# Score ring of three places in mid-tile, the fourth for the side work of tile n-1

### What does this kernel compute?

```python
def _L1_attn_ref(x, w_in, b_in, w_out, b_out):       # h = 16 heads, d = 8 each
    x_proj = (x @ w_in.T + b_in).reshape(b, l, h, -1)
    q, k, v = jnp.split(x_proj, 3, axis=-1)
    att = jax.nn.softmax(jnp.einsum('blhd,bmhd->blmh', q, k) * scale, axis=2)
    opt = jnp.einsum('blmh,blhd->blhd', att, v).reshape(b, l, d)   # v of the query itself
    return opt @ w_out.T + b_out
def _L1_ffn_ref(x, Wr, br, W1, b1, W2, b2):          # one expert for all tokens
    top1 = jnp.argmax(jnp.einsum('bh,he->be', x.mean(axis=1), Wr) + br, axis=-1)
    h = jax.nn.relu(jnp.einsum('bnh,bhf->bnf', x, W1[top1]) + b1[top1][:, None, :])
    return jnp.einsum('bnf,bfh->bnh', h, W2[top1]) + b2[top1][:, None, :]
# x = x + _L1_attn_ref(layernorm(x), ...) + _L1_ffn_ref(layernorm(x), ...)
```

### What does the change do?

In the middle of a tile (halves 4 to 27) the halves go round three places only; the first and the last four use all four. The fourth place (banks 6 and 7) then holds all the side work of tile n-1: hidden layer, replicated factors, expert's output and attention output. Expert and attention output are summed in one PSUM group, so that VectorE makes one addition into x per tile instead of three. The expert's hidden bias is no longer added by ScalarE per partition, but by a matmul of one row with ones, so one Relu covers two chunks. Side matmuls are issued one at a time behind a score half. The last tile's side work follows its last half.

```diff
@@ -23,19 +23,30 @@
 
 
 
-NS, BUFS = 2, 4
-OTHERS = {14: "A", 20: "C", 26: "B", 32: "D"}
+NS = 2
 HALVES = [(h, s) for s in range(NS) for h in range(H1)]
 NC = len(HALVES)
-TURNS = list(HALVES)
-for _p in sorted(OTHERS):
-    TURNS.insert(_p, OTHERS[_p])
-AT = {v: k for k, v in OTHERS.items()}
-
-FIRST_OTHERS = {18: "A", 22: "B", 28: "C", 32: "D"}
-FIRST_TURNS = list(HALVES)
-for _p in sorted(FIRST_OTHERS):
-    FIRST_TURNS.insert(_p, FIRST_OTHERS[_p])
+
+
+def slot_of(p):
+
+    return p % 4 if p < 4 or p >= NC - 4 else (p - 4) % 3
+
+
+def last_user(p):
+
+    for q in range(p - 1, p - NC - 1, -1):
+        if slot_of(q % NC) == slot_of(p):
+            return q
+
+
+SIDE = 6
+HIDDEN = {7: 0, 9: 1, 11: 2, 13: 3}
+BIAS = {8: 0, 10: 1, 12: 2, 14: 3}
+RELU = {9: 0, 13: 1}
+REPLICATE, WEIGH = 16, 16
+OUT = {18: 0, 19: 1, 20: 2, 21: 3}
+ATTN_OUT, FINISH = 22, 23
 
 EARLY = 10
 EXPERTS, FF = 8, 512
@@ -85,7 +96,7 @@
         bin_nat = sb("bin_nat", [1, 3 * C])
         bin_row = sb("bin_row", [1, 3, D1, H1])
         outb = sb("outb", [P, 3, C])
-        c1T = sb("c1T", [P, FC])
+        b1_row = sb("b1_row", [1, FF])
         wr_s = sb("wr_s", [C, EXPERTS])
         br_s = sb("br_s", [1, EXPERTS])
         gate = sb("gate", [1, 3, EXPERTS])
@@ -187,7 +198,7 @@
         q_in = [sem("q_in0"), sem("q_in1")]
         l_scores, l_max, l_slots = sem("l_scores"), sem("l_max"), sem("l_slots")
         mn_ready, h_ready = sem("mn_ready"), sem("h_ready")
-        biased, ffn_done, ffn_added = sem("biased"), sem("ffn_done"), sem("ffn_added")
+        biased = sem("biased")
         h_done, comb, comb_e, f_done, opt_ready, o_done, o_ready, stored = (
             sem("h_done"), sem("comb"), sem("comb_e"), sem("f_done"), sem("opt_ready"), sem("o_done"),
             sem("o_ready"), sem("stored"))
@@ -309,7 +320,7 @@
             read_keys(T - 1, 1, kst_tail)
             sp_.wait_ge(kv_done, T)
             sp_.dma_start(w1e, W1[bass.ds(e, 1)].rearrange("e c f -> (e c) f")).then_inc(exp_in, 16)
-            sp_.dma_start(c1T[:], b1[bass.ds(e, 1), :].rearrange("e (p f) -> p (e f)", f=FC)).then_inc(exp_in, 16)
+            sp_.dma_start(b1_row[:], b1[bass.ds(e, 1), :]).then_inc(exp_in, 16)
             write_queries(T - 1, 1)
             sp_.dma_start(w2e, W2[bass.ds(e, 1)].rearrange("e (p f) c -> p (e f) c", f=FC)).then_inc(exp2_in, 16)
             sp_.dma_start(outb[:, 1, :], b2[bass.ds(e, 1), :].broadcast_to([P, C])).then_inc(exp2_in, 16)
...
@@ -662,31 +673,25 @@
                 act.wait_ge(comb, t * 5 + 1)
                 act.activation(fT[:, 2, :], fT[:, 1, :], ACT.Exp).then_inc(comb_e, 1)
 
-            def hidden(t, g):
+            def relu(t, g, x):
 
                 act.wait_ge(h_done, t * 2 + g + 1)
                 if later(t):
-                    act.wait_ge(ffn_done, t * 2)
-                b = 2 * (AT["AB"[g]] % BUFS)
-                for n in range(2):
-                    f = 2 * g + n
-                    last = act.activation(hT[:, f, :], ps[:, b, n * P:(n + 1) * P], ACT.Relu, bias=c1T[:, f:f + 1])
-                last.then_inc(h_ready, 1)
-
-            def attend(t, lagged, turns=TURNS, start=0):
-                for p, turn in enumerate(turns):
-                    if p < start:
-                        continue
-                    if isinstance(turn, tuple):
-                        exp_half(t, turn, 2 * (p % BUFS))
-                    if lagged and p == 3:
+                    act.wait_ge(o_done, t)
+                act.activation(hT[:, 2 * g:2 * g + 2, :].rearrange("p f c -> p (f c)"),
+                               ps[:, x + g, 2 * P * g:2 * P * g + 2 * P], ACT.Relu).then_inc(h_ready, 1)
+
+            for p in range(EARLY, NC):
+                exp_half(0, HALVES[p], 2 * (p % 4))
+            with act.Fori(1, T) as t:
+                for p in range(NC):
+                    exp_half(t, HALVES[p], 2 * slot_of(p))
+                    if p == 3:
                         combine_exp(t - 1)
-                    if turn in ("A", "B"):
-                        hidden(t, "AB".index(turn))
-
-            attend(0, False, FIRST_TURNS, EARLY)
-            with act.Fori(1, T) as t:
-                attend(t, True)
+                    if p in RELU:
+                        relu(t - 1, RELU[p], SIDE)
+            relu(T - 1, 0, 0)
+            relu(T - 1, 1, 0)
             combine_exp(T - 1)
 
 
...
@@ -980,53 +985,36 @@
                 dve.tensor_reduce(fT[:, 0, 0:H1], lnm[:, bass.ds(t, 1), :].rearrange("p a (h s) -> p (a h) s", s=NS),
                                   AX.X, ALU.min).then_inc(mn_ready, 1)
 
-            def weigh(t):
+            def weigh(t, x):
 
                 dve.wait_ge(f_done, t + 1)
                 if later(t):
                     dve.wait_ge(o_done, t)
-                dve.tensor_tensor(optT[:], vT[:, tok(t)], ps[:, 2 * (AT["A"] % BUFS) + 1, 0:P], ALU.mult
-                                  ).then_inc(opt_ready, 1)
-
-            def finish(t):
+                dve.tensor_tensor(optT[:], vT[:, tok(t)], ps[:, x + 1, P:2 * P], ALU.mult).then_inc(opt_ready, 1)
+
+            def finish(t, x):
 
                 dve.wait_ge(o_done, t + 1)
-                dve.wait_ge(ffn_added, (t + 1) * 2)
                 xv = x1[:, bass.ds(t, 1), :].rearrange("p a c -> p (a c)")
-                dve.tensor_tensor(xv, xv, ps[:, 2 * (AT["B"] % BUFS) + 1, 0:C], ALU.add).then_inc(o_ready, 1)
-
-            def add_ffn(t, g):
-                dve.wait_ge(ffn_done, t * 2 + g + 1)
-                if g:
-                    dve.wait_ge(ffn_added, t * 2 + 1)
-                elif not later(t):
-                    dve.wait_ge(biased, 2)
-                xv = x1[:, bass.ds(t, 1), :].rearrange("p a c -> p (a c)")
-                dve.tensor_tensor(xv, xv, ps[:, 2 * (AT["CD"[g]] % BUFS), 0:C], ALU.add).then_inc(ffn_added, 1)
-
-            def maxima(t, lagged, turns=TURNS, start=0):
-                for p, turn in enumerate(turns):
-                    if p < start:
-                        continue
-                    if isinstance(turn, tuple):
-                        max_half(t, turn, 2 * (p % BUFS))
-                    if lagged and p == 1:
+                dve.tensor_tensor(xv, xv, ps[:, x + 1, 0:C], ALU.add).then_inc(o_ready, 1)
+
+            for p in range(EARLY, NC):
+                max_half(0, HALVES[p], 2 * (p % 4))
+            dve.wait_ge(biased, 2)
+            with dve.Fori(1, T) as t:
+                for p in range(NC):
+                    max_half(t, HALVES[p], 2 * slot_of(p))
+                    if p == 1:
                         row_maxima(t - 1)
-                    if lagged and turn == "A":
-                        weigh(t - 1)
-                    if lagged and turn == "B":
-                        finish(t - 1)
-                    if turn in ("C", "D"):
-                        add_ffn(t, "CD".index(turn))
-
-            maxima(0, False, FIRST_TURNS, EARLY)
-            with dve.Fori(1, T) as t:
-                maxima(t, True)
+                    if p == WEIGH:
+                        weigh(t - 1, SIDE)
+                    if p == FINISH:
+                        finish(t - 1, SIDE)
             row_maxima(T - 1)
             dve.wait_ge(comb, (T - 1) * 5 + 3)
             dve.reciprocal(fT[:, 5, 0:H1], fT[:, 4, 0:H1]).then_inc(comb, 1)
-            weigh(T - 1)
-            finish(T - 1)
+            weigh(T - 1, 0)
+            finish(T - 1, 0)
 
 
         @block.tensor
...
@@ -1289,94 +1277,81 @@
             tiles(pe, step, 2)
 
 
-            def replicate(t):
-
-
+            def hidden(t, f, x):
+
+                pe.matmul(ps[:, x + f // 2, f * P:(f + 1) * P], w1e[:, f:FF:FC], xn1T[:, tok(t)],
+                          start=True, stop=False)
+
+            def add_bias_row(t, f, x):
+
+                last = pe.matmul(ps[:, x + f // 2, f * P:(f + 1) * P], b1_row[:, f:FF:FC], ones[0:1, :],
+                                 start=False, stop=True)
+                if f % 2:
+                    last.then_inc(h_done, 1)
+
+            def replicate(t, x):
+
+
+                pe.wait_ge(h_ready, t * 2 + 2)
                 pe.wait_ge(comb, t * 5 + 5)
-                pe.transpose(ps[:, 2 * (AT["A"] % BUFS) + 1, 0:P], frep[:], ident[:]).then_inc(f_done, 1)
-
-            def attn_out(t):
-
-                pe.wait_ge(opt_ready, t + 1)
-                pe.matmul(ps[:, 2 * (AT["B"] % BUFS) + 1, 0:C], optT[:], w_outT[:], start=True, stop=True
-                          ).then_inc(o_done, 1)
-
-            def hidden(t, g):
-
-                for n in range(2):
-                    f = 2 * g + n
-                    last = pe.matmul(ps[:, 2 * (AT["AB"[g]] % BUFS), n * P:(n + 1) * P], w1e[:, f:FF:FC],
-                                     xn1T[:, tok(t)], start=True, stop=True)
-                last.then_inc(h_done, 1)
-
-            def expert_out(t, g):
-
-                pe.wait_ge(h_ready, t * 2 + g + 1)
-                for n in range(2):
```

(114 more changed lines are left out.)

### Where does the old version spend its time?

One profiled execution on the slowest core, in us unless ns is written; L12 is line 12 of the kernel. 1 busy time (PEld: TensorE's weight loads), 2 busy tenths in 40 slices (PEclk: granted clock), 3 DMA queues, 4 the chain that ended last, 5 costly groups with the idle time before them and its releaser, 6 DMA issues.

```text
span 869.5 us, 13631 instructions
## 1 busy us (share of the span) xinstructions
PE 618.4 (71%) x3257; PEld 316.3 (36%) x3257; DVE 816.6 (94%) x1163; ACT 790.0 (91%) x1868; POOL 185.5 (21%) x242
## 2 busy tenths in 40 slices
PE   5679999999976666667666576666667666675764
PEld 4668877877853221212112121211212122121211
DVE  6769998998987999999999999999999999999996
ACT  3777877877877999999999999999999999999997
POOL 4425445445431211010101101011010101101010
PEclk9989999999995555555555555555555555555555
DMA  6000022041524100000000000000000000000000
GB/s 176 2 1 13 17 49 43 14 64 27 57 38 86 24 1 21 12 9 21 0 21 0 21 12 9 21 0 21 9 12 12 9 21 0 21 12 9 21 0 6
DMA packets 58996, 19.84 MB, mean 23 GB/s; under 512 B 48988, under 2 KB 58593, under 8 KB 58849
## 3 DMA queue, kind: packets, MB, share of 16 engines
q1 hardware_dynamic: 58976, 19.62, 11.1%
HBM read 13.84 MB, written 5.77 MB: 23 GB/s over the span
## 4 chain that ended last, share of the span: by engine, by line
ACT 44%; issue 30%; PE 12%; DVE 10%; SPq 1%; POOL 1%; DMA 1%; ACTq 1%; DVEq 0%; POOLq 0%
ACT ps L582 29%; ACT sp L564 9%; DVE lnm L860 6%; PE ps L1215 2%; PE ps L1193 2%; PE ps L1175 2%; PE ps L1163 2%; ACT xkT L673 2%; ACT pTs L479 1%; PE ps L1208 1%; DVE yTs L732 1%; PE ps L1144 1%; ACT vs L479 1%; DVE st L704 1%; ACT parts L646 1%
## 5 line engine op out<-in xcount | busy, mean ns | idle before, releaser
L860 DVE TENSOR_REDUCE lnm<-ps 128x1024 f32 (+1 forms) x512 | 586.8, 1212 | 6.0 <-PE ps L1215 5.2
L582 ACT ACTIVATE ps<-ps,lnm 128x1024 f32<-128x1024 f32 x512 | 557.7, 1092 | 5.7 <-DVE lnm L860 1.9
L1215 PE MATMUL ps<-kst,qst 48*128 48x512 bf16 x1024 | 303.2, 602 | 175.2 <-ACT ps L582 170.0
L1215 PEld LDWEIGHTS ps<-kst,qst 48*128 48x128 bf16 x1024 | 52.2, 101 | 406.1 <-ACT ps L582 376.5
L582 ACT ACTIVATION_READ_ACCUMULATOR ps<-ps,lnm (+1 forms) x512 | 102.4, 200 | 0.0
L448 POOL TENSOR_TENSOR fT<-fT,lnm 128x32 f32<-128x32 f32 x16 | 3.9, 246 | 458.3 <-ACT ps L582 458.3
L564 ACT ACTIVATE sp<-sp,z 128x128 f32<-128x128 f32 x256 | 99.0, 394 | 1.7 <-DVE z L839 1.5
L414 POOL TENSOR_TENSOR sp<-sp,z 128x512 f32<-128x512 f32 x64 | 65.3, 1041 | 120.0 <-DVE z L848 120.0
L1317 PE MATMUL ps<-xkT 128*128 128x128 f32 x128 | 39.1, 461 | 15.6 <-ACT ps L582 15.6
L564 ACT ACTIVATION_READ_ACCUMULATOR sp<-sp,z 128x1 f32 x256 | 49.6, 194 | 0.0
L350 POOL TENSOR_TENSOR fT<-fT,cst 128x16 f32<-128x16 f32 x15 | 43.6, 2908 | 1.2
(11 more groups left out here) (161 smaller groups left out, 657.9 us busy)
## 6 DMA issues: line engine op xcount, KB each, us to landing
qst<-scr_q SPq DMA_DIRECT2D x64, 96.0 KB, 2.4
scr_k<-parts SPq DMA_DIRECT2D x16, 96.0 KB, 1.9
scr_q<-parts SPq DMA_DIRECT2D x16, 96.0 KB, 2.0
kst<-scr_k SPq DMA_DIRECT2D x3, 384.0 KB
xs<-in_L_attn_x SPq DMA_DIRECT2D x4, 256.0 KB, 3.3
biasm<-in_alibi SPq DMA_DIRECT2D x1, 1024.0 KB, 5.4
scr_q<-parts SPq DMA_DIRECT2D x16, 64.0 KB, 1.8
out<-x SPq DMA_DIRECT2D x16, 64.0 KB, 1.6
```

Source lines behind the costliest of these rows:

```text
L582: act.activation(bank(b, 2), bank(b, 2), ACT.Exp, bias=col(lnm), accum_out=col(lz)).then_inc(l_slots, 1)
L860: dve.tensor_reduce(lnm[:, bass.ds(t, 1), i:i + 1].rearrange("p a b -> p (a b)"), bank(b, 2), AX.X, ALU.max, negate=True).then_inc(l_max, 1)
L1215: last = pe.matmul(ps[:, b + n, :], qst[rows, h, :], kst[rows, c, h, :], start=True, stop=True)
```

### How long did it take before?

| what | before |
|---|---|
| time, median of 3 | 870.5 us |
| the profiled execution's own time | 871.28 us |
| its span | 869.5 us |
| VectorE (DVE) busy | 816.6 us (94%) |
| ScalarE (ACT) busy | 790.0 us (91%) |
| TensorE (PE) matmul busy | 618.4 us (71%) |
| row maxima, L860, 512 of them | busy 586.8 us, idle before them 6.0 us |
| exponentials, L582, 512 of them | busy 557.7 us, idle before them 5.7 us |
| score matmuls, L1215, 1024 of them | busy 303.2 us, idle before them 175.2 us |
| expert's output matmuls, L1317 | 128 records, mean 461 ns |

### What was expected?

VectorE's row maxima were taken to set the pace. From 870.5 us, 7 us saved on additions, 8 us added by TensorE's side slots and 2.8 us at the end gave about 874 us; it named 873 us, range 864 to 881.

### Did it help?

The kernel now needs 2.4% more time.

The changed kernel takes 890.75 us (median of 4 runs, 890.03 to 891.62), the kernel before 870.42 us in the same job: a ratio of 1.0236 with an interval of [1.0222, 1.025], 20.3 us slower. The prediction named 873 us with a range of 864 to 881 us; the direction came true, the size did not, by 18 us.

What follows compares the result with a forecast made beforehand.

Steps and rivals of the forecast that it cites:

- VectorE's pace and the saving: VectorE's maxima, about 1.135 us each, set the pace; two additions fewer per tile save about 7 us in 16 tiles.
- Three places suffice by themselves: In the score ring, a place's trip takes 3.17 us against 3.41 us for three maxima, so three places are enough.
- The slack falls to 0.24 us: In the score ring, going from four places to three cuts the slack from 1.37 us to 0.24 us.
- 0.7 us for two records: On TensorE, one float32 side matmul is two records, estimated at 0.23 us each plus a fixed gap of 0.23.
- the slot of 1.22 us: On TensorE, scores of 0.54 us plus one side matmul take about 1.22 us, 0.08 over VectorE's pace.
- 0.55: Loss per tile from TensorE's side slots: 0.4 us for eight slots, about 0.15 for the output's five; some 8 us in 15.
- The end: After the last tile's scores, its network adds 2.8 us: 2.3 for bare output matmuls, 0.5 for the hidden part.
- The outcome that the prediction gave as its strongest rival: A side matmul fits TensorE's idle half-slot, the ring keeps 1.135 us, only the end costs: 867 us; chance of faster 0.3.

### Why the prediction had the direction right and the size wrong

The main cause, outright: with the expert's matmuls left out of the tiles the changed kernel took 868.4 us, with them 890.75 us. A float32 side matmul behind a score half makes TensorE's slot (from the scores of one half to those of the next) 1.27 to 1.30 us long where VectorE needs 1.135 us. Thirteen such slots stand in a tile, twelve of them the expert's, and a ring of three places has next to no reserve for them. The expert's twelve cost 1.48 us a tile, 22 us in 15. More than half of that is the four new bias-row matmuls: with them left out a tile took 0.78 us less, and the kernel 876.35 us.

**VectorE's pace and the saving: right, and somewhat better than stated.** The prediction gave 0.2 to 0.25 us for each of the two additions that leave VectorE, 7 us in all. In the changed kernel the weighting and the addition left hold the maxima back by 0.2 us each, so a tile without other losses would be 32 x 1.135 + 0.5 = 36.8 us for 37.48 before: 0.67 us saved a tile, 10 us in 15. More than the two additions themselves went, since the maxima had also waited behind some of them (from 627.27 to 627.73 us in the kernel before).

**Three places suffice by themselves: nearly.** The prediction computed a trip of 3.17 us for a place, from scores to scores, against three maxima in 3.41 us, and charged nothing for the ring alone. Without the expert's matmuls a tile took 37.13 us against the ideal of 36.8 us, 0.3 us for the ring with ScalarE's Relu and small exponential in it.

**"The slack falls to 0.24 us" and is there to be spent: this step failed.** The trip of 3.17 us was read at 295 us, in the first tile, which stands ahead of the loop. In the loop the shortest time from scores to their maximum is 0.74 to 0.75 us in either kernel, not 0.66, and from the maximum to the exponential 1.34 us, not 1.25; a place of the changed kernel goes round in 3.36 us at best (scores at 630.92, the next in it at 634.28). That leaves 0.05 us of slack, not 0.24. What the loop's instructions have and the first tile's have not is a waiting instruction of their own ahead of each maximum and each exponential (46 to 64 ns); that this makes the trip longer fits, but no run changed it alone. Once a tile ScalarE also runs the small exponential (611.94 us in the changed kernel) just ahead of half 4's exponential at 612.06, which makes that one start 1.44 us after its maximum (610.62, two maxima past 608.35). The place that it frees is the one that the first slot with side work takes, at 613.31. Its maximum was due at 614.00, one pace behind the one at 612.87, and starts at 614.07. So the ring enters the run of eight slots 0.06 us late and with nothing to spend.

**"0.7 us for two records", the slot of 1.22 us: this step failed too, and it weighs most.** In the kernel before, four records (two side matmuls) had taken 1.15 us, and the estimate split them into 0.23 us each and a fixed part of 0.23. In the last tile, where output matmuls follow each other, eight records take 1.66 us (883.41 to 885.07), 0.21 us each; four records then leave a fixed part of 0.32 us, and two take 0.73 us, as 628.92 to 629.65 shows. Hidden and bias matmuls take 0.76. The slot is 1.27 to 1.30 us. Over a pace of 1.135 us an error of 0.05 to 0.08 us in the slot about doubles the excess, from 0.08 to 0.13 and 0.165 us. Eight slots then lose 1.3 us and the 0.06 ahead of them, and five 0.65 less what slack there is; measured were 1.4 and 0.4 us, 1.8 us a tile where the prediction had 0.55. That is 19 us more in 15 tiles. The saving came out some 5 us better (10 us in the tiles and 2.6 us at the first one for 7), the end 1.6 us worse, which leaves the 15 us between the prediction's sum of 874 us and the 889 that these terms make. The 873 us that it named lie 18 us under the measured 890.75.

Most of the fixed part shows in a row: behind a side matmul TensorE's weight loads stand 0.22 us before those of the scores, with "issue" as the reason where no wait for a place covers it. A score matmul uses 48 rows of the array, from row 0 or 64, and the side work 128, or one for a bias row. The 0.22 us also stands at the end between a hidden matmul of 128 rows and a bias row of one, both float32, and not between output matmuls of one kind. There eight hidden and bias matmuls in turn took 0.76 us each, while with the bias rows left out the four hidden ones took 1.94 us together, 0.49 each. The Trainium skill, TensorEngine Tiling (Array Packing), under Tiling Modes, Key Properties, says that a change of tiling mode drains the engine; these rows fit that, if different numbers of rows mean different modes, which no trace names.

**What a free slot gives back.** The prediction took each run of slots by itself. When the bias rows were left out, every second slot was free, yet the stretch still lost 0.6 us: TensorE waited up to 0.58 us in the free slots for places, as a late half returns its place late. A trip of 3.36 us over three places allows a slot of 1.12 us at best, so a free slot wins back 0.015 us at most while a side slot loses 0.165.

**What the depth is worth, in part an estimate.** In a kernel that wrote the side results into the place of the scores, ahead of them, four places in place of three were worth 29.9 us (901.85 for 931.72 us). That run carried waits of its own, so it shows that the depth counts, not how much of the changed kernel's loss it is. Its first run of eight slots, ahead of those waits, fits the trip: with 0.76 us of side work inside it a trip is 4.12 us, four paces are 4.54, so 0.42 us of the 1.32 is borne by the ring and 0.9 lost, and 0.9 us was measured. By the same sum a ring of four places with the side work outside it would have 1.18 us of reserve for this run. That is an estimate; no run measured it.

**The end: right in kind, short in size.** The prediction had 2.8 us more, the output matmuls 2.3 and the hidden part 0.5. The end grew by 4.4 us. The output: from the weighting to the addition it is 2.88 us (883.07 to 885.95), in the kernel before 1.18 (865.98 to 867.16), so 1.7 us for the predicted 2.3. The hidden part: from the last minimum to the weighting it is 6.8 us for 4.0 before, so 2.8 us for the predicted 0.5. Eight matmuls hold the second Relu to 880.43, and the small exponential of the combination stands behind it in ScalarE's order, which put the network's time on the path of the combination. The bias rows are what made the hidden part cost: with them left out the end took 9.3 us in place of 11.9, against 7.5 in the kernel before, and what is left of the growth is the output's.

**The outcome that the prediction gave as its strongest rival, 867 us with no loss in the tiles.** For that a single side matmul would have had to fit into the rest of a slot beside 0.54 us of scores, in 0.6 us; it takes 0.73 to 0.76 us.

### What carries over to other kernels?

Where an engine just off the pace gets small pieces of work one by one, measure what a single piece costs it with its changeover, not a share of a longer block: here one float32 matmul took 0.73 us alone between scores and 0.42 us among its like. Compare the resulting slot with the pace to a hundredth of a microsecond; with a ring at its least depth every excess is lost, and free slots behind it hardly bring it back. Read the trip of a place where the loop runs, not in a part ahead of it: here it was 3.36 us in the loop and 3.17 in the first tile, and the difference was most of the slack. And before an addition or bias is moved from an engine that paces to one that shows 29% idle, look whether that idle time lies in the slots that the work goes to.

### What did the runs show of the hardware?

- A bias row is not cheap for having one row: its records (1x128 against 128 columns) take 515 ns in the mean, the hidden ones with 128 rows 519 ns, and both make a slot of 1.30 us. The Trainium skill, TensorE: Matmul & The Clock Gate, under Why this matters for your kernels, says that a single matmul with 32 rows of contraction takes the same time as one with 128, and the trace agrees, for one row too.
- Matmuls with 128 rows and with one row in turn took 0.76 us each; with 128 rows alone they took 0.49 us each (1.94 us for four), TensorE's granted clock being 0.50 in both.
- From scores to their maximum it was at least 0.74 us in the loop, and 0.66 us in the first tile (295.65 to 296.31) at the same granted clock of 0.50; from the maximum to its exponential at least 1.34 us, and 1.25 in the first tile. In the loop each has a waiting instruction of its own (46 to 64 ns).
- VectorE's 1024-column maxima last 1.21 us and can start 1.135 us apart, so up to 0.08 us a maximum is lost without idle time, and its busy share (93% after, 94% before) hardly tells a kernel that lost 20 us from one that did not.
- In-order issue on SyncE made a store's wait for one addition into a wait of TensorE for a load: with the addition four halves later VectorE idled 7.6 us in 14 tiles, up to 0.70 us in one.
